# Running 24 more blocks of a mixture of experts ahead of the last block tables, with 16 result buffers and padding sent early

## What was changed

Blocks 40 to 63 (`NBE` to `NBT`) become certain blocks too: the early tables cover 64 blocks, and the 24 new ones run in the loop of the late blocks, without waiting for the last batch's rows or for the late tables. The late tables are made in four steps between them, after blocks 42, 44, 46 and 48. Blocks' results have 16 buffers in the loop (4 before), and `y_at` holds 32 columns (8 before). A row buffer is free once its block has been transposed and its list picked, no longer when the result has been stored. The padding is sent during blocks 8 to 39, from seven batches' counts: five blocks' length (640 rows) for each expert, where it was one block's length (128 rows) from the final counts. GpSimd waits for all padding, scatters the last batch's rows (that is no longer woven with the early results), and goes on to the late results. The residual of each batch is read beside the late blocks into buffers of its own, and the sums run on VectorE alone. One clearing of a buffer in the last turn goes. The run lengths of the last turn are new for all engines.

```diff
 NXS, NYS, NFS = 12, 4, 4
-SURE = ((BATCH - 2) * SEQ * TOPK - EXPERTS * (P - 1)) // P
-NBE = min(SURE, 40)
-NBL = NBLK - NBE
+NYR, NYA = 16, 8 * 4
+PADS = SEQ // P + 1
+NBT = ((BATCH - 2) * SEQ * TOPK - EXPERTS * (P - 1)) // P // NYS * NYS
+NBE = min(NBT, 40)
+NBL = NBLK - NBT
+def block_places():
+    places, filled, last = [], collections.Counter(), {}
+    for b in range(NBLK):
+        j = b - NBE
+        early = j < NXE or NXE + NXS <= j < NBT - NBE
+        place = early, b % NXE if early else j - NXE if b < NBT else (b - NBT) % NXS
+        filled[place] += 1
+        places.append((*place, filled[place], last.get(place)))
+        last[place] = b
+    return places
+BLOCK_PLACES = block_places()
+TABLES_AT = [NBE + 2 + 2 * i for i in range(4)]
 LAST = {
...
+        def y_gone(eng, b):
+            eng.wait_ge(y_out[b % NYR], 16 * (b // NYR + 1))
...
 # SyncE, early_in
                 for b in range(NBE):
                     yield
-                    row = sp.value_load(block_row[0:1, b:b + 1], min_val=0, max_val=DUMMY)
-                    if b >= NXE:
-                        sp.wait_ge(y_out[(b - NXE) % NYS], 16 * ((b - NXE) // NYS + 1))
-                    sp.dma_start(e_xs[:, b % NXE], rows_dram[bass.ds(row, P)]).then_inc(xe_in[b % NXE], 16)
+                    rows_in(b)
+                    if b == 8:
+                        sp.wait_ge(early_v.sem, early_v.counted.get("early_counts", 1))
+                        sp.dma_start(rows_dram[DUMMY:DUMMY + P], pad[:, :]).then_inc(pads, 16)
+                    for e in range((b - 8) * EXPERTS // (NBE - 8), (b - 7) * EXPERTS // (NBE - 8)) if b >= 8 else ():
+                        end = sp.value_load(counts[0:1, e:e + 1], min_val=0, max_val=EXPERTS * CAP - PADS * P)
+                        sp.dma_start(rows_dram[bass.ds(end, PADS * P)].rearrange("(r p) c -> p r c", p=P),
+                                     pad[:, :].unsqueeze(1).broadcast_to([P, PADS, ROW])).then_inc(pads, 16)
+            def rows_in(b):
+                early, slot, _, before = BLOCK_PLACES[b]
+                row = sp.value_load(block_row[0:1, b:b + 1], min_val=0, max_val=DUMMY)
+                if before is not None:
+                    sp.wait_ge(x_copied, before + 1)
+                    sp.wait_ge(picks, 4 * (before // NYS) + 4)
+                sp.dma_start((e_xs if early else xs)[:, slot], rows_dram[bass.ds(row, P)]).then_inc((xe_in if early else xs_in)[slot], 16)
             def blocks_in():
-                sp.dma_start(rows_dram[DUMMY:DUMMY + P], pad[:, :]).then_inc(pads[0], 16)
-                pad_rows(sp, 0)
+                sp.wait_ge(ra.sem, ra.named(BATCH - 1, "mn"))
+                for b in range(NBE, NBT):
+                    rows_in(b)
                 sp.wait_ge(scattered.sem, scattered.at(BATCH, 0))
-                sp.wait_ge(pads[0], 16 * (EXPERTS // 2 + 1))
-                sp.wait_ge(pads[1], 16 * (EXPERTS // 2))
                 sp.wait_ge(tables, 2)
...
+                for b in range(NBT, NBLK):
+                    rows_in(b)
+                    c, last_of = divmod(b - NBT, NXS - NYS)
+                    if last_of == NXS - NYS - 1 and c < BATCH:
+                        sp.dma_start(residual[c], tokens(x3_dram[c])).then_inc(res_in[c], 16)
             def sums_io():
...
                         if c >= NFS:
-                            sp.wait_ge(f_out[c % NFS], 16 * (c // NFS))
+                            sp.wait_ge(f_sum, c - NFS + 1)
...
-                        sp.dma_start(final[:, c % NFS, TOPK], tokens(x3_dram[c])).then_inc(f_in[c % NFS], 16)
...
 # GpSimd
             def experts_out(blocks, y):
-                for b in blocks:
+                for n, b in enumerate(blocks):
                     yield
                     pool.wait_ge(y_copied, b + 1)
-                    g.indirect_dma_start(y_dram, bass.IndirectOffsetOnAxis(ap=y_at[:, b % (2 * NYS):b % (2 * NYS) + 1], axis=0),
-                                         y[:, b % NYS], None).then_inc(y_out[b % NYS], 16)
-            def sums():
-                for c in range(BATCH):
-                    pool.wait_ge(f_in[c % NFS], 16 * (TOPK + 1) * (c // NFS + 1))
-                    g.tensor_tensor(final[:, c % NFS, 2], final[:, c % NFS, 2], final[:, c % NFS, 3], ALU.add).then_inc(f_half, 1)
+                    g.indirect_dma_start(y_dram, bass.IndirectOffsetOnAxis(ap=y_at[:, b % NYA:b % NYA + 1], axis=0),
+                                         y[:, n % y.shape[1]], None).then_inc(y_out[b % NYR], 16)
...
-            last = itertools.chain(rest_part(BATCH - 1), late_part(BATCH - 1))
+            last = rest_part(BATCH - 1)
             beside = itertools.chain(late_part(BATCH - 2), experts_out(range(NBE), e_ys))
             weave(last, beside, LAST["POOL"])
-            for _ in experts_out(range(NBE, NBLK), ys):
+            pool.wait_ge(pads, 16 * (EXPERTS + 1))
+            for _ in itertools.chain(late_part(BATCH - 1), experts_out(range(NBE, NBLK), ys)):
                 pass
-            sums()
...
 # ScalarE
-            act.wait_ge(lv.sem, lv.named(BATCH - 1, "routed"))
-            pad_rows(act, 1)
             experts()
...
 # VectorE, experts
                         d.tensor_copy(hTb[0:EI, b % 2], bank[4 + b % 2][0:EI, 0:P]).then_inc(ht_copied, 1)
+                        if b in TABLES_AT:
+                            block_tables(TABLES_AT.index(b))
...
-                        if b >= NYS:
-                            dve.wait_ge(y_out[b % NYS], 16 * (b // NYS))
-                        d.tensor_copy(ys[:, b % NYS], bank[6 + b % 2][:, 0:HID]).then_inc(y_copied, 1)
+                        if b >= NBE + NYR:
+                            y_gone(dve, b - NYR)
+                        d.tensor_copy(ys[:, (b - NBE) % NYR], bank[6 + b % 2][:, 0:HID]).then_inc(y_copied, 1)
 # VectorE, sums
                     d.tensor_tensor(part[:, 0], part[:, 0], part[:, 1], ALU.add).then_inc(f_pair, 1)
-                    dve.wait_ge(f_pair, 2 * c + 1)
-                    d.tensor_tensor(part[:, TOPK], part[:, TOPK], part[:, 0], ALU.add).then_inc(f_pair, 1)
-                    dve.wait_ge(f_pair, 2 * c + 2)
-                    dve.wait_ge(f_half, c + 1)
-                    d.tensor_tensor(part[:, TOPK], part[:, TOPK], part[:, 2], ALU.add).then_inc(f_sum, 1)
+                    d.tensor_tensor(part[:, 2], part[:, 2], part[:, 3], ALU.add).then_inc(f_pair, 1)
+                    dve.wait_ge(f_pair, 3 * c + 1)
+                    d.tensor_tensor(residual[c], residual[c], part[:, 0], ALU.add).then_inc(f_pair, 1)
+                    dve.wait_ge(f_pair, 3 * c + 3)
+                    d.tensor_tensor(residual[c], residual[c], part[:, 2], ALU.add).then_inc(f_sum, 1)
...
 # TensorE
-            block_tables()
             experts()
             def experts():
-                pe.wait_ge(tables, 2)
-                pe.wait_ge(own_ready, 2)
                 pe.wait_ge(h_ready, NBE)
                 pe.wait_ge(y_copied, NBE)
+                pe.wait_ge(L.freed_sem(("rank", 0)), L.freed_at(0, ("rank", 0)))
                 for s in range(NBE, NBLK + 3):
                     if s < NBLK:
+                        if s == NBT:
+                            pe.wait_ge(tables, 2)
...
+                        if b - 1 in TABLES_AT:
+                            tables_taken(TABLES_AT.index(b - 1))
                         t_.transpose(bank[4 + b % 2][0:EI, 0:P], h_tok[:, b % 2], ident[:, :]).then_inc(ht_ready, 1)
+                        if b in TABLES_AT:
+                            pe.wait_ge(ht_copied, b)
+                            block_tables(TABLES_AT.index(b))
```

More of the change, by code:

```diff
@@ L9 @@
+import collections
 import itertools
@@ L335, in build @@
         spare = sb("spare", NBL)
-        own_row = sb("own_row", NBL)
-        table = sb("table", 2 * NBL + EXPERTS, I32, parts=1)
+        own_row = sb("own_row", NBLK)
+        table = sb("table", 2 * NBLK + EXPERTS, I32, parts=1)
         scratch = sb("scratch", EXPERTS + 2 * NBL, parts=EXPERTS)
-        mine_all = sb("mine", 6 * NYS * TOPK + 4 * NYS)
         done_early = sb("done_early", 2, parts=EXPERTS)
-        y_at = sb("y_at", 2 * NYS, I32)
+        y_at = sb("y_at", NYA, I32)
         mask = sb("mask", NE, BF16)
@@ L487, in build @@
         ones_row = tri[0:1, 0:P]
-        assert at[0] <= 13 * SEQ
-        block_row, block_expert, counts = table[:, 0:NBL], table[:, NBL:2 * NBL], table[:, 2 * NBL:]
+        assert at[0] <= 20 * SEQ
+        block_row, block_expert, counts = table[:, 0:NBLK], table[:, NBLK:2 * NBLK], table[:, 2 * NBLK:]
         stats = sb("stats", NT * 6)[:, :].rearrange("p (t n) -> p t n", t=NT)
@@ L551, in build @@
         moe_in, tables = sem("moe_in"), sem("tables")
-        pads = [sem(f"pads{i}") for i in range(2)]
+        pads = sem("pads")
         own_ready, picks = sem("own_ready"), sem("picks")
@@ L556, in build @@
         xs_in = [sem(f"xs_in{i}") for i in range(NXS)]
-        y_out = [sem(f"y_out{i}") for i in range(NYS)]
```

(166 more changed lines are left out.)

75 lines of the change are left out of this document (25 added, 50 removed), and 15 rows, old and new, of the table LAST.

## What the kernel has to compute

```python
BATCH, SEQ, HID, EXPERTS, EI, TOPK = 8, 512, 256, 32, 96, 4
x = x + selective_scan(layernorm(x))        # L0 attention
x = x + modulated_ffn(layernorm(x))         # L0 feed-forward
x = x + gated_linear_attention(layernorm(x))  # L1 attention; x is now "x3"
x = x + moe(layernorm(x))                   # L1 feed-forward, below

def moe(x):                                 # x: 4096 rows of 256
    probs = softmax(x @ router_w.T)         # 32 experts
    rw, sel = top_k(probs, 4)
    rw = rw / sum(rw)
    for gw, uw, dw, e in experts:           # 256->96 twice, 96->256
        w_tok = sum(where(sel == e, rw, 0))
        acc += w_tok[:, None] * ((silu(x @ gw.T) * (x @ uw.T)) @ dw.T)
    return acc
```

## Where the time went without the edit

| what | value |
|---|---|
| median of 3 runs (lowest, highest) | 3111.36 us (3107.47, 3117.94) |
| the profiled execution's own time | 3143.88 us |
| its span in the trace | 3142.1 us |
| TensorE busy | 2583.4 us, 82% |
| VectorE, ScalarE, GpSimd busy | 69%, 42%, 21% |
| mean granted TensorE clock, of full | 0.885 |
| moved by DMA | 275.55 MB, 88 GB/s |

### Profiler output for the unedited kernel

One profiled execution on the slowest core, in us unless ns is written; L12 is line 12 of the kernel. 1 busy time (PEld: TensorE's weight loads), 2 busy tenths in 40 slices (PEclk: granted clock), 3 DMA queues, 4 the chain that ended last, 5 costly groups with the idle time before them and its releaser, 6 DMA issues. The chain is left out here.

```text
span 3142.1 us, 37400 instructions
## 1 busy us (share of the span) xinstructions
PE 2583.4 (82%) x11125; PEld 1331.6 (42%) x11125; DVE 2172.2 (69%) x3009; ACT 1322.1 (42%) x2151; POOL 644.2 (21%) x579
## 2 busy tenths in 40 slices
PE   4569897989888988897889888988998788966990
PEld 2124344434443444343534443445444444544660
DVE  4984977597759885978587848884888441444556
ACT  5224643464346433644364436443544213422330
POOL 3000101021103111302130212021202120153554
PEclk8779998999889988998999888988898869978995
DMA  2311221123102310331033102320232610125548
GB/s 104 117 64 45 86 99 41 45 86 120 48 23 107 106 63 13 109 106 65 20 101 107 68 23 86 116 75 23 72 117 87 151 55 29 54 91 161 150 143 332
DMA packets 119875, 275.55 MB, mean 88 GB/s; under 512 B 14288, under 2 KB 62816, under 8 KB 119408
## 3 DMA queue, kind: packets, MB, share of 16 engines
q1 hardware_dynamic: 103536, 232.20, 22.6%
q0 software_dynamic: 13824, 38.55, 3.4%
q10 hardware_dynamic: 2304, 2.20, 0.2%
HBM read 220.91 MB, written 51.98 MB: 87 GB/s over the span
## 5 line engine op out<-in xcount | busy, mean ns | idle before, releaser
L1953 PE MATMUL bank<-scan,ident 128*128 128x512 f32 x1024 | 542.2, 665 | 108.5 <-DVE scan L1311 96.3
L1302 DVE TENSOR_TENSOR_SCAN scan<-scan 128x1024 f32<-128x1024 f32 x256 | 586.4, 2291 | 61.7 <-PE bank L1856 20.1
L1030 ACT ACTIVATE scan<-scan 128x511 f32<-128x511 f32 x512 | 339.0, 715 | 231.2 <-DVE scan L1302 230.6
L1953 PEld LDWEIGHTS bank<-scan,ident 128*128 128x128 f32 x1024 | 199.7, 207 | 392.4 <-issue 259.1
L1311 DVE TENSOR_TENSOR scan<-scan 128x1024 f32<-128x1024 f32 x256 | 312.4, 1220 | 40.5 <-POOL g_ss L740 24.2
L1334 DVE TENSOR_TENSOR scan<-scan 128x1024 f32<-128x1024 f32 x256 | 318.6, 1245 | 30.1 <-PE bank L1953 17.5
L760 POOL DMA_INDIRECT rows_dram<-stage,slot_at x128 | 218.9, 1710 | 448.1 <-DVE scan L1302 373.5
L1476 DVE TENSOR_REDUCE rest<-bank 128x2 f32<-128x1024 f32 (+3 forms) x176 | 195.1, 1125 | 84.5 <-PE bank L2012 79.4
L1856 PE MATMUL bank<-hT,wslot 128*128 128x512 f32 x512 | 247.7, 606 | 2.5 <-PE bank L1953 2.5
L1077 ACT ACTIVATE rest<-bank 128x2048 f32<-128x2048 f32 (+3 forms) x128 | 158.2, 1236 | 128.8 <-PE bank L2032 128.8
L1856 PE MATMUL bank<-xT,scan 128*128 128x512 f32 (+1 forms) x352 | 190.8, 694 | 17.9 <-ACT hT L1050 12.6
(11 more groups left out here) (327 smaller groups left out, 4045.3 us busy)
## 6 DMA issues: line engine op xcount, KB each, us to landing
scan<-bc_dram SPq DMA_DIRECT2D x256, 512.0 KB
wslot<-wt SPq DMA_DIRECT2D x64, 384.0 KB, 3.1
scan<-y_dram SPq DMA_DIRECT2D x32, 512.0 KB, 10.1
rest<-rows_dram SPq DMA_DIRECT2D x120, 134.0 KB
scan<-wt SPq DMA_DIRECT2D x4, 1536.0 KB, 13.7
scan<-rows_dram SPq DMA_DIRECT2D x40, 134.0 KB, 2.2
xa<-x SPq DMA_DIRECT2D x8, 512.0 KB, 3.8
x_dram<-xb SPq DMA_DIRECT2D x8, 512.0 KB
```

Source lines behind the costliest of these rows:

```text
L1030: i = a.activation(decay[:, unit % 2, n, 1:], dt[:, c, 1:], ACT.Exp, scale=a_neg[:, c, 2 * pair + n:2 * pair + n + 1])
L1302: d.tensor_tensor_scan(flat, decay[:, unit % 2].rearrange("p n t -> p (n t)"), flat, 0.0, ALU.mult, ALU.add).then_inc(decay_used.sem, 1)
L1953: m = t_.matmul(A.bank(("y", c)), ident[:, :], drive[:, unit % NDRIVE, n], start=(pair == 0 and n == 0), stop=(pair == NPAIR - 1 and n == 1))
```

## Timing with the edit

The edit saved 1.5% of the run time.

| what | before | after |
|---|---|---|
| median | 3111.36 us | 3068.62 us |
| lowest to highest of 5 runs each | 3107.47 to 3117.94 | 3061.96 to 3074.02 |
| ratio of the runs | 1 | 0.9849, 95% interval 0.9827 to 0.9871 |
| profiled execution's own time | 3143.88 us | 3072.97 us |
| moved by DMA | 275.55 MB | 293.12 MB |

The kernel became 42.7 us (1.4%) faster. The two traces differ by more, 3142.1 against 3071.2 us, because the profiled execution of before took 26 us more than its slowest timed run.

The account below looks back on a forecast made before the run. Bounds: a 33 us TensorE hole, then TensorE for the late blocks and DMA for the sums. Gains 33 + 3 - 6 + 11 = 41, less 4 for padding, gave 37 us: 3074 us, range 3054 to 3099.

Parts of the forecast that it names:

- hole of TensorE: Between last early and first late block: 24 certain blocks, 43 us of work, fill TensorE's 33 us wait; gain 33 us.
- tail of the early blocks: End of the early blocks: the stuttering last ones close up, perhaps 3 us gained.
- table steps, with pace of the blocks: Late loop: four table steps go back on TensorE and VectorE between blocks, about 6 us lost.
- sums: After the last result, set by DMA: one of six transfers goes, 69.4 us to 58, gain 11 us.
- early padding, fivefold: Queue of the row loads: padding grown to 22 MB delays row loads and GpSimd's scatter; 4 us taken off the gain.
- 1.8 us a block: Late blocks: 120 blocks from 2852.0 to 3072.7 us, 1.8 us each, set by TensorE.
- 16 buffers bridge the scatter: Certain blocks: 16 buffers hold 29 us of results while GpSimd scatters for 20 us, so TensorE should not stop.
- feared as one of 45: Padding fills the queue, slows early blocks, delays the scatter 40 us, fills the buffers: 45 us cost, 3120 us; slower given 0.05.
- 127 us of transfer: Early padding on the row loads' queue: up to 127 us of transfer, mostly fitting in 2700 to 2800 where DMA is little busy.

## Looking back

### Why the prediction was right

Forecast 3074 us, measured 3068.6 (3065.8 on a second chip); the range of 3054 to 3099 held it. The main cause of the 43 us is the hole that is gone: TensorE stood 30.3 us between the last early and the first late block in a second trace of the kernel before, and 1.8 us in the trace after. With the rows of the 24 blocks held back until the last batch was scattered, the kernel took 3098.5 us, 30 us more. The second cause is the sums, 70.1 us before and 58.4 after.

Counted in those traces from the store of the last batch's residual on, which comes shortly before the hole, before has 332.4 us and after 291.6, a gain of 40.8. The terms, one by one:

| term | forecast | measured |
|---|---|---|
| hole of TensorE | 33 gained | 28.5 gained (30.3 to 1.8) |
| tail of the early blocks | 3 gained | 1.0 lost (23.9 to 24.9, store to last early matmul) |
| table steps, with pace of the blocks | 6 lost | 1.6 gained (208.2 to 206.6, first late block to last result) |
| sums | 11 gained | 11.7 gained |
| early padding, fivefold | 4 lost | none seen |

The total of 37 us forecast against 40.8 measured is in part luck. The hole and the early blocks were put 8.5 us too high, and the table steps with the pace 7.6 us and the padding 4 us too low. With 0.7 us more from the sums, these errors leave 3.8. The mechanism of the hole and of the sums was right; the price of the table steps and of the padding was not.

- **Hole.** The mechanism was right: 24 blocks last longer than the hole. Its size and the closing up of the early blocks were read from the profiled execution of 3143.9 us, which no timed run came near (3107 to 3118). In the repeated profile the hole is 30.3 us and the early blocks don't stutter. So 36 us were forecast for what gave 27.5. The 33 us also hold the last early matmul, which starts at 2818.6 and ends at 2819.8 us: the first trace's own hole is 32.2 us. What ended the hole was the padding: in the repeated trace it was issued until 2829.3 us, and the last scatter began at 2819.8.
- **Pace.** The forecast took 1.8 us a block, and that failed for the same reason. The repeated profile has 1.67 us (119 blocks in 199.2 us), and after it is 1.66 (197.7 us). The 24 certain blocks last 40.5 us, still more than the hole.
- **Table steps.** Six us were too many. Block 52, behind all four steps, starts 21.6 and 21.3 us after block 40 in the two traces after, and in the repeated trace of before the block at the same place, twelve after the first late one, starts 20.0 us after it. The steps cost less than 2 us. The 107 blocks from there to the last take 176.0 us after and 179.2 before, which gives that back; no run shows why.
- **Buffers.** The forecast that 16 buffers bridge the scatter held: no wait of TensorE over 1.9 us up to the last block. With 4 the kernel took 3080.6 us, 12 more, with a single stop of VectorE of 10.0 us, and the pace behind it was the same (1.65 us a block).
- **Sums.** One transfer of six less was forecast as 11 us and measured as 11.7. With the residual reads put back into the sums they took 69.0 us, and the whole kernel 3087.0. Of these 18 us, 10.6 lie in the sums. In that version's one trace another 5.3 lie ahead of the store of the last batch's residual (2784.9 against 2779.6 us), where its code is the same; where they come from is open.
- **Padding.** The early padding was taken for a cost of 4 us and feared as one of 45. It raised the DMA share from 0.24 to 0.68 and cost nothing that shows: the last padding is issued at 2771.6 us in the trace after, 35 us before the scatter that waits for it. The 127 us of transfer that were feared are five times the 25.5 us of the old padding, but those were the time in which two engines issued it, and a five times larger padding is issued as fast: one at 2701.0 us is followed by the next row load at 2702.2. What the forecast did not weigh is what late padding costs: sent at its old size beside the 24 blocks, by SyncE alone, it made the kernel 22 us slower (3087.9 against 3065.8 us on one chip), because SyncE took 39.3 us to issue it and block 64 waited 18.9 us for its rows. So padding sent late in that way loses 22 of the 51 us that the change gained on that chip. Shared between SyncE and ScalarE, as the kernel before did it, late padding might fit; that was not run.

The parts aren't to be added up: taking back the blocks costs 30 us, the padding 22 and the buffers 12, 64 together where the change gained 43. Each of them opens one stop of TensorE behind the last early block. The 24 blocks fill the hole, and the other two keep another from opening behind the fill. Nor is a reopened hole the old one: the padding ended it in the kernel before, and with the blocks held back the scatter did, after a wait of 27.0 us.

The clock gave no help of its own. The first late blocks start at the lower clock in both: the transposes of a block take 0.69 us after the hole, and 1.42 us for two blocks in the trace after, against 0.38 to 0.41 us in later blocks; all three full windows between 2850 and 3000 show 1.00 in the repeated trace of before and in the trace after. In 2750 to 2800 the granted clock rose from 0.80 to 1.00, but the last early matmul ends no sooner for it (2803.6 and 2804.5 us). The Trainium skill, "TensorE: Matmul & The Clock Gate", section "What's actually happening", says that the throttled state is the default and that activity releases it; this trace agrees, with a granted clock of 0.62 in 2800 to 2850 of the repeated trace of before, where TensorE is busy 20.0 of 50 us, and 1.00 in the next 50 us, where it is busy 49.1.

### What to carry to other kernels

A hole at the seam of two stages is closed by work that is certain before the seam's data are known, but everything that the seam does must then have room beside that work: enough result buffers for the time in which the storing engine is taken, and no queue in which small transfers stand ahead of the next loads. Bulk that is sent early and is too large can be cheaper than exact bulk sent late, as 22 MB here cost nothing that shows in a stretch with idle DMA, while 32 transfers of 134 KB, issued by one engine ahead of the next loads, cost 22 us. Before terms are read from a trace, compare the profiled execution's own time with the timed runs; where it lies outside, as 3144 against 3107 to 3118 here, take a second profile or distrust the waits.

### What the runs showed of the hardware

- **Issue of transfers is a resource.** SyncE issued paddings of 134 KB, whose address comes from a register, every 1.2 us, alone (32 in 39.3 us) as well as with ScalarE issuing another 16 beside it (16 in 18.7 us, so 32 in 19.6). In the first trace of before the 16 took 25.5 us. The Trainium skill, "DMA: Bandwidth & Descriptors", section "Issuing engines are not separate DMA queues", says that issuing on several engines saves only the sequencer's time, usually small beside the transfer. Here it isn't small: such a padding lands 1.8 us after its issue (median, in the version with late padding), one engine took twice as long as two to issue them, and the measurement decides.
- **Two engines adding at once.** VectorE's second addition of a batch took 3.26 us beside GpSimd's, and one of the same size took 1.14 us without. The second trace of before:

```profile
3051.88 1.23 DVE L1795 TENSOR_TENSOR scan<-scan 128x1024 f32<-128x1024 f32 x1 [13.78 <-DMA scan<-x_dram]
3051.94 3.37 POOL L836 TENSOR_TENSOR scan<-scan 128x1024 f32<-128x1024 f32 x1 [11.33 <-DMA scan<-x_dram]
3053.14 3.25 DVE L1797 TENSOR_TENSOR scan<-scan 128x1024 f32<-128x1024 f32 x1
```

The Trainium skill, "SBUF — State Buffer", section "SBUF: two separate sides", says that VectorE and GpSimd share a port pair that one of them holds for a whole instruction. The trace agrees: VectorE's first addition, begun just before GpSimd's, takes 1.23 us as it does without GpSimd, and its second ends at 3056.4 us, 1.1 after GpSimd's. Yet the sums gained at most about 1 us from it: with only the residual reads put back they took 69.0 us, against 70.1 in the kernel before.
- **A DMA share of 0.68 did no harm that shows.** With the early padding left out, the store of the last batch's residual was issued at 2775.5 us. With it, it was issued at 2779.6 and 2771.3 us in two traces.
